# A fused attention, scan and attention kernel: double-buffered norms between the phases, and the middle of an attention step rearranged

## What was changed

In attention, the product with v and the task of a step move from behind the second block of scores to between the first and the second; ScalarE does the context eviction, then the task, and then the step's second exponential. The four max tasks are one step later. In `between`, the loops are unrolled, the small tiles of the norm (`RowNorm`, otherwise as `Norm`), `xn`, `xT`, `bc` and two PSUM banks are doubled, all loads of `nt` are issued at the start into 8 buffers, the scaling of `xn` goes to ScalarE and the addition of the beta row to GpSimd, two passes replace four in the node's norm, and the Exp and Ln of softplus stand once at the end, for four batches, after Relu and Abs taken group by group.

```diff
-    tasks = {10: ("mix_prev", 0), 4: ("max", 1), 12: ("max", 2), 20: ("max", 3), 28: ("max_next", 0)}
+    tasks = {10: ("mix_prev", 0), 5: ("max", 1), 13: ("max", 2), 21: ("max", 3), 29: ("max_next", 0)}
...
             b_order.append(("exp", step, 0))
-            b_order.append(("exp", step, 1))
             task = task_at(step, ffn)
...
+            b_order.append(("exp", step, 1))
...
-                    if i == 1 and step >= 2:
+                    if i == 0 and step >= 2:
                         pe_pv(pe, u, p, step - 2, rb.count(u, kind, ("exp", step - 2, 1)))
-                    elif i == 1 and kind != "first":
+                    elif i == 0 and kind != "first":
...
-                    if i == 1 and task in rb.held(kind):
+                    if i == 0 and task in rb.held(kind):
                         pe_task(pe, u, p, kind, task)
...
                 act_exp(act, u, kind, step, 0)
-                act_exp(act, u, kind, step, 1)
-                task = task_at(step, ffn)
-                if task in rb.held(kind):
-                    act_task(act, u, p, kind, task)
                 if step == 1 and kind != "first":
                     act_ctx(act, u - 1, 3)
                 elif step in (9, 17, 25):
                     act_ctx(act, u, step // 8 - 1)
+                task = task_at(step, ffn)
+                if task in rb.held(kind):
+                    act_task(act, u, p, kind, task)
+                act_exp(act, u, kind, step, 1)
...
+class RowNorm:
...
+    def shifts(self, nc, dve, j):
+        nc.vector.scalar_tensor_tensor(out=self.shift[j % 2][:, :], in0=self.mean_var[j % 2][:, :, 0], scalar=-1.0,
+                                       in1=self.rdev[j % 2][:, :], op0=ALU.mult, op1=ALU.mult
+                                       ).then_inc(self.shift_ready, 1)
...
 def between(...):
...
             def _(pe):
+                if add_node:
+                    turn_node(0)
+                    turn_node(1)
+                if scan:
+                    pe.wait_ge(w_loaded, 16)
+                for j in range(NG):
                     if x_ln:
                         pe.wait_ge(x_normed, j + 1)
+                        wait(pe, xT_copied, j - 1)
...
+                    if add_node and j + 2 < NG:
+                        turn_node(j + 2)
                     if scan:
                         pe.wait_ge(xT_copied, j + 1)
+                        wait(pe, taken, j)
...
             def _(dve):
...
+                def add(j):
+                    at = j % 2
+                    node_ln.inverse(nc, dve, j)
...
+                    for t in range(4):
+                        op = nc.vector.scalar_tensor_tensor(
+                            out=scaled[at][:, t, :], in0=tiles(t), scalar=node_ln.mean_var[at][:, t, 0:1],
+                            in1=gb[:, 0, :], op0=ALU.subtract, op1=ALU.mult)
...
+                    dve.wait_ge(biased, j + 1)
+                    for t in range(4):
+                        row = xres[:, 4 * j + t, :]
+                        op = nc.vector.scalar_tensor_tensor(
+                            out=row, in0=scaled[at][:, t, :], scalar=node_ln.rdev[at][:, t:t + 1], in1=row,
+                            op0=ALU.mult, op1=ALU.add)
...
+                for j in range(NG):
+                    more = j + 1 < NG
+                    if add_node and more:
+                        node_variance(j + 1)
                     if x_ln:
+                        if not add_node and more:
+                            x_variance(j + 1)
+                        x_scale(j)
+                        if add_node and more:
+                            add(j + 1)
+                            x_variance(j + 1)
+                    else:
+                        add(j)
                 if scan:
+                    for b in range(B):
+                        dve.wait_ge(log_ready, b + 1)
+                        delta = scan["delta"][:, b * S:(b + 1) * S]
+                        nc.vector.tensor_tensor(delta, delta, mag[:, b, :], ALU.add)
...
             def _(act):
+                def normalise(j):
...
+                    for t in range(4):
+                        op = nc.scalar.activation(xn[j % 2][:, t, :], xres[:, 4 * j + t, :], ACT.Identity,
+                                                  scale=x_ln.rdev[j % 2][:, t:t + 1], bias=x_ln.shift[j % 2][:, t:t + 1])
...
+                def take(j):
...
+                    nc.scalar.activation(scan["delta"][:, j * HALF:(j + 1) * HALF], banks[:, delta_bank, :], ACT.Relu)
+                    nc.scalar.activation(mag[:, b, half * HALF:(half + 1) * HALF], banks[:, delta_bank, :], ACT.Abs)
...
+                for j in range(NG):
+                    more = j + 1 < NG
+                    if add_node and more:
+                        node_ln.root(nc, act, j + 1)
+                    if x_ln:
+                        if not add_node and more:
+                            x_ln.root(nc, act, j + 1)
+                        normalise(j)
+                        if scan and j > 0:
+                            take(j - 1)
+                        if add_node and more:
+                            x_ln.root(nc, act, j + 1)
+                        copy_turned(j)
+                if scan:
+                    take(NG - 1)
...
+                    for b in range(B):
+                        nc.scalar.activation(mag[:, b, :], mag[:, b, :], ACT.Exp, scale=-1.0).then_inc(emag_ready, 1)
+                    act.wait_ge(ones_ready, 2)
+                    for b in range(B):
+                        act.wait_ge(emag_ready, b + 1)
+                        nc.scalar.activation(mag[:, b, :], mag[:, b, :], ACT.Ln, bias=ones[:, :]).then_inc(log_ready, 1)
```

More of the change, by code:

```diff
@@ L1093, in _, with __init__, variance, root @@
                 sp.wait_ge(s.node_stored, cnt(units, 16, 16))
+class RowNorm:
+    def __init__(self, ph, name, eps):
+        self.eps = eps
+        two = lambda n, shape: [ph.sb(f"{name}_{n}{k}", shape) for k in range(2)]
+        self.stats, self.mean_var, self.var_eps = two("stats", [P, 4, 6]), two("mean_var", [P, 4, 2]), two("var_eps", [P, 4])
+        self.dev, self.rdev, self.shift = two("dev", [P, 4]), two("rdev", [P, 4]), two("shift", [P, 4])
+        self.stats_done = ph.sem(f"{name}_stats_done")
+        self.aggr_done = ph.sem(f"{name}_aggr_done")
+        self.var_ready = ph.sem(f"{name}_var_ready")
+        self.dev_ready = ph.sem(f"{name}_dev_ready")
+        self.rdev_ready = ph.sem(f"{name}_rdev_ready")
+        self.shift_ready = ph.sem(f"{name}_shift_ready")
+    def variance(self, nc, dve, tiles, j):
+        at = j % 2
+        for t in range(4):
+            last = nc.vector.bn_stats(self.stats[at][:, t, :], tiles(t))
+        last.then_inc(self.stats_done, 1)
+        dve.wait_ge(self.stats_done, j + 1)
+        for t in range(4):
+            last = nc.vector.bn_aggr(self.mean_var[at][:, t, :], self.stats[at][:, t, :])
+        last.then_inc(self.aggr_done, 1)
+        dve.wait_ge(self.aggr_done, j + 1)
+        nc.vector.tensor_scalar(self.var_eps[at][:, :], self.mean_var[at][:, :, 1], self.eps, None,
+                                ALU.add).then_inc(self.var_ready, 1)
+    def root(self, nc, act, j):
+        act.wait_ge(self.var_ready, j + 1)
+        nc.scalar.activation(self.dev[j % 2][:, :], self.var_eps[j % 2][:, :], ACT.Sqrt).then_inc(self.dev_ready, 1)
+    def inverse(self, nc, dve, j):
+        dve.wait_ge(self.dev_ready, j + 1)
+        nc.vector.reciprocal(self.rdev[j % 2][:, :], self.dev[j % 2][:, :]).then_inc(self.rdev_ready, 1)
+        dve.wait_ge(self.rdev_ready, j + 1)
+    def shifts(self, nc, dve, j):
+        nc.vector.scalar_tensor_tensor(out=self.shift[j % 2][:, :], in0=self.mean_var[j % 2][:, :, 0], scalar=-1.0,
+                                       in1=self.rdev[j % 2][:, :], op0=ALU.mult, op1=ALU.mult
+                                       ).then_inc(self.shift_ready, 1)
 def between(nc, banks, xres, ident, tag, nodes=None, ln_gb=None, add_node=False, to_nodes=False, scan=None,
@@ L1101, in between @@
         ph = Phase(nc, ctx, tag)
[L1102 to L1114, removed]
+        if add_node:
+            gb = ph.sb("gb", [P, 2, C])
+            nt = ph.sb("nt", [P, NG, HALF])
+            scaled = [ph.sb(f"scaled{k}", [P, 4, C]) for k in range(2)]
+            node_ln = RowNorm(ph, "node_ln", 1e-6)
+            loaded = [ph.sem(f"loaded{j}") for j in range(NG)]
+            turned, scaled_ready, biased, x_ready = (ph.sem(n) for n in ("turned", "scaled_ready", "biased", "x_ready"))
+        x_ln = RowNorm(ph, "x_ln", 1e-5) if to_nodes or scan else None
+        if x_ln:
+            xn = [ph.sb(f"xn{k}", [P, 4, C]) for k in range(2)]
+            xT = [ph.sb(f"xT{k}", [P, HALF]) for k in range(2)]
+            x_normed, xT_done, xT_copied = (ph.sem(n) for n in ("x_normed", "xT_done", "xT_copied"))
+        const = ph.sem("const")
+        stored = [ph.sem(f"stored{k}") for k in range(2)]
```

(185 more changed lines are left out.)

72 lines of the change are left out of this document (12 added, 60 removed).

## The program it belongs to

```python
def _L0_attn_a_ref(x, ...):       # 16 heads of 8, q and k normalised, softmax, projection
    ...
def _L0_ffn_ref(inputs, ...):
    nodes = {-1: inputs}
    for c in range(6):
        ...
        o = _mha(q, k, v, Wq[c], Wk[c], Wv[c], Wo[c])
        nodes[c] = act_w[c] * o + q
    return _layernorm(nodes[5], ln_g, ln_b)

def _L0_attn_b_ref(x, W_in, W_out, ...):
    u, delta, BC = jnp.split(x @ W_in.T, 3, axis=-1)
    u = conv(u)                    # four taps along the sequence
    delta = jax.nn.softplus(delta)
    def step(h, xt):
        ...
        h = h * jnp.exp(d_t[:, :, None] * A_T[None]) + b_t[:, None, :] * u_t[:, :, None]
        y = jnp.einsum('bdn,bn->bd', h, c_t)
        return (h, y)
    ...
    return (y + u * D_param) @ W_out.T

x = x + _L0_attn_a_ref(_layernorm(x), ...)
x = x + _L0_ffn_ref(_layernorm(x), ...)
x = x + _L0_attn_b_ref(_layernorm(x), ...)
x = x + _L0_ffn_ref(_layernorm(x), ...)
```

## Where the time went without the edit

| what | value |
|---|---|
| time, median of 3 runs | 6307.44 us (6303.2 to 6307.76) |
| profiled execution: its time, and its span | 6312.05 us, 6310.1 us |
| busy: TensorE, VectorE, ScalarE, GpSimd | 90%, 83%, 69%, 23% |
| row maxima of the two ffn attentions (VectorE): busy, idle ahead of them | 3799.6 us, 583.1 us (556.2 of it for TensorE) |
| exponentials of the same (ScalarE): busy, idle ahead of them | 2977.4 us, 700.7 us (679.1 of it for TensorE) |
| enter_scan on VectorE: first and last instruction | starts at 3303.13 us, ends at 3424.48 us |
| enter_ffn2: first statistics to the last eviction's end | 3925.79 to 3954.56 us |
| leave: first statistics to the end of the span | 6261.71 to 6310.1 us |

### One profiled run, no edit

How to read it: one execution, slowest core, us unless ns; L and a number is a source line. 1 busy time by engine, 2 the same in 40 slices (tenths; PEclk the granted TensorE clock), 3 DMA queues, 4 the chain that set the end, 5 groups by cost and what they waited for, 6 DMA issues and landing times. The chain is left out here.

```text
span 6310.1 us, 106443 instructions
## 1 busy us (share of the span) xinstructions
PE 5690.0 (90%) x40132; PEld 1743.5 (28%) x40132; DVE 5244.1 (83%) x8871; ACT 4382.2 (69%) x5129; POOL 1422.3 (23%) x1634
## 2 busy tenths in 40 slices
PE   4699994999999999999984787699999999999996
PEld 4122221222222222222221222122222222222221
DVE  4789875988888888888856999688888888888885
ACT  2377771777777777777764565377777777777774
POOL 0122111122122112212202875121222122122210
PEclk8799995999999999999996999799999999999997
DMA  3443322443344344344410000433443443344341
GB/s 126 66 74 64 55 45 59 87 88 63 84 91 71 73 91 90 62 82 91 72 39 21 0 1 7 88 64 80 90 75 71 90 91 64 81 90 80 68 78 48
DMA packets 260641, 435.35 MB, mean 69 GB/s; under 512 B 80304, under 2 KB 101936, under 8 KB 259120
## 3 DMA queue, kind: packets, MB, share of 16 engines
q1 hardware_dynamic: 260144, 428.70, 34.5%
HBM read 168.96 MB, written 47.86 MB: 34 GB/s over the span
## 5 line engine op out<-in xcount | busy, mean ns | idle before, releaser
L847 DVE TENSOR_REDUCE ffn_half_max<-banks 128x1 f32<-128x512 f32 x6144 | 3799.6, 681 | 583.1 <-PE banks L600 556.2
L721 ACT ACTIVATE ffn_probs<-banks 128x1024 f32<-128x1024 f32 x3072 | 2977.4, 1021 | 700.7 <-PE banks L617 679.1
L617 PE MATMUL banks<-ffn_q_stack,ffn_k_stack 64*128 64x512 bf16 (+1 forms) x12288 | 2435.0, 379 | 42.3 <-DMA ffn_q_stack<-ffn_max_rows 11.1
L600 PE MATMUL banks<-ffn_k_stack,ffn_q_stack 64*128 64x512 bf16 x6144 | 2155.9, 386 | 63.6 <-DMA ffn_q_stack<-ffn_q_parts 57.3
L627 PE MATMUL banks<-ffn_probs,ffn_v 128*32 128x512 f32 x12288 | 1635.6, 605 | 0.0
L617 PEld LDWEIGHTS banks<-ffn_q_stack,ffn_k_stack 64*128 64x128 bf16 (+1 forms) x12288 | 728.7, 94 | 1544.4 <-ACT ffn_probs L721 1048.7
L600 PEld LDWEIGHTS banks<-ffn_k_stack,ffn_q_stack 64*128 64x128 bf16 x6144 | 572.0, 94 | 933.5 <-DVE ffn_half_max L847 687.1
L847 DVE TENSOR_REDUCE first_half_max<-banks 128x1 f32<-128x512 f32 x1024 | 634.5, 682 | 93.7 <-PE banks L600 91.0
L824 POOL CAST ffn_max_parts<-ffn_negmax 128x16 bf16<-128x16 f32 x192 | 38.0, 198 | 2795.0 <-DVE ffn_negmax L852 2751.9
L721 ACT ACTIVATE first_probs<-banks 128x1024 f32<-128x1024 f32 x512 | 497.8, 1021 | 159.3 <-PE banks L617 157.0
L617 PE MATMUL banks<-first_q_stack,first_k_stack 64*128 64x512 bf16 (+1 forms) x2048 | 410.3, 387 | 34.9 <-DMA first_q_stack<-first_max_rows 24.9
(11 more groups left out here) (227 smaller groups left out, 3772.3 us busy)
## 6 DMA issues: line engine op xcount, KB each, us to landing
ffn_k_stack<-ffn_k_parts SPq DMA_DIRECT2D x576, 128.0 KB
ffn_q_stack<-ffn_q_parts SPq DMA_DIRECT2D x576, 128.0 KB, 9.5
ffn_xk<-node_values SPq DMA_DIRECT2D x48, 512.0 KB, 4.5
ffn_xq<-node_values SPq DMA_DIRECT2D x48, 512.0 KB, 5.7
ffn_xv<-node_values SPq DMA_DIRECT2D x48, 512.0 KB, 7.3
ffn_oT<-ffn_ctx_sb SPq DMA_DIRECT2D x768, 32.0 KB, 2.3
ffn_xr<-node_values SPq DMA_DIRECT2D x48, 512.0 KB, 4.2
ffn_rspread<-reciprocals SPq DMA_DIRECT2D x192, 128.0 KB
```

The costliest lines, as they stand in the source:

```text
L600: nc.tensor.matmul(a_bank(key), qs[pa][rows, 4 * b + pair, qb * P:(qb + 1) * P], ks[pa][rows, 4 * b + pair, half * HALF:(half + 1) * HALF] ...
L617: return nc.tensor.matmul(out[:, b, :], ks[p][rows, at, kb * P:(kb + 1) * P], qs[p][rows, at, (g % 2) * HALF:(g % 2 + 1) * HALF], start=ma ...
L721: nc.scalar.activation(probs[:, at:at + 2, :], b_banks(key), ACT.Exp).then_inc(s.b_taken, 1)
L847: nc.vector.tensor_reduce(half_max[:, g % 2, r % 2, (r % 8) // 2, b, r // 8:r // 8 + 1], a_bank(key), AX.X, ALU.max, negate=True).then_inc ...
```

## Expected

VectorE's row maxima were taken to pace attention, and chains through single buffers the phases between. Savings of 33 + 14 + 8 less 4 lost in attention gave 51 us, from 6307 to 6256 us, range 6225 to 6285.

## Timing with the edit

The kernel needs nearly the same time, 0.17% less.

| | time | ratio to before, 95% interval |
|---|---|---|
| before, 19 runs | 6310.29 us (6303.2 to 6313.88) | |
| after, 19 runs | 6300.52 us (6288.49 to 6306.2) | 0.9983 [0.9976, 0.9990] |

What follows compares the result with a forecast made beforehand.

Steps and rivals of the forecast that it cites:

- The norms: Phases between attention parts: 33 us saved entering the scan, 14 entering the attention parts and 8 in the last phase.
- Entering the scan: Phase before the scan: eight groups with start and tail fall from 121 to 88 us, 33 saved.
- The last phase: Final phase, 48 us from its first statistics: loses about 1 us a group, 8 us saved.
- The two phases that enter an attention: Entering each attention part: double buffers and scaling on ScalarE cut a group from 3.4 to 2.4 us, 7 saved per phase.
- That is the same cycle, turned by half a step: Attention: TensorE's new order, repeated, equals the old and ScalarE's turns with it; attention loses 0 to 10 us, likeliest 4.
- They have steps to spare: Attention: only the max tasks move against the others, by one step, and have slack for it; no loss priced.
- The negations: Attention: 0.17 us negations of the maxima may leave the task gaps of steps 2 and 10; 0 to 10 us lost, likeliest 4.
- The rival that I priced: Attention: turned order breaks overlap at tasks, 56 units lose 1.2 us each, 67 us, giving about 6320; chance of slower 0.05.

## Review

### Why the prediction was right in sign and wrong in size

The forecast was 6256 us, 51 us faster, from 55 us gained in the norms and 4 us lost in attention. Measured were 6300.5 us beside 6310.3, faster by 0.17%. That lies within the 0.2% to which I had given a chance of 0.04; I had given 0.91 to more.

- **The norms, forecast 55 us in all: right in sum, and partly by luck.** With the new phases between and the old attention the kernel took 6255.9 us beside 6312.2, 56 us faster. The parts were off both ways, by the traces, which show some 52 us in these phases: 46.7 + 9.3 - 2.2 - 1.6. Entering the scan was forecast at 33 us and gave 46.7: the phase itself went from 121.4 to 84.1 us, with 24 table loads of 1.28 us cut to 3, and the scan's own start followed 9 us sooner, which I had not counted. The last phase was forecast at 8 and gave 9.3.
- **The two phases that enter an attention, forecast 14 us: wrong.** I took each group of four tiles to fall from 3.4 to 2.4 us with two buffers. It stayed at 3.43 us. Each of the two phases grew from 28.8 to 30.5 us, and the stretches that hold them by 2.2 and 1.6 us. I had not followed ScalarE's order: it scales a group (1.64 us), waits for TensorE (1.20), copies (0.60), and scales the next group only then, so a second buffer is never filled ahead.
- **"That is the same cycle, turned by half a step", forecast 4 us lost: the step that failed.** I held the new order of a step to be the old one turned by half a step, and so nearly free. This is the main cause of the missing 41 us: the attention lost 44.6 us, and 28 to 29 us of them come from one ring that did not turn. The orders of TensorE and ScalarE did turn alike, but the ring of three banks behind the row maxima did not. 128 tiles a unit are padded to 129 with an empty place, and the two tiles behind it find two banks. They used to be followed by two ordinary tiles; now the product with v and the k projection follow at once, VectorE has one tile of 0.62 us less for the pause of 3.24 us, and idles 2.53 us for 1.93 in 46 of the 48 units of the two long attentions; with the smaller loss in the other two that is 28.4 us in all. With the empty place moved half a step and nothing else, the changed kernel took 6271.9 us, 28.7 less. With the same two lines added to the kernel before, that one took 6339.7 us beside 6311.2, 28.5 more.
- **The other 16 us of the attention's loss: their cause stays open.** With the empty place moved the kernel took 6271.9 us, and 6255.9 us with the old attention. The typical long unit is the same in the two, 91.8 us. By the profiles the difference lies in the first attention (10.5 us, though the same code can differ by 8 us there) and, with 6 us, in the long ones, most of it in uneven waits of TensorE at step 16 of a unit for the rows of maxima: VectorE idles there for 4.3 to 4.9 us in all with the old order of a step, in three kernels, and for 9.2 to 14.2 us with the turned one, in four.
- **"They have steps to spare", of the four max tasks: not free, but no loss in the typical unit either.** With the empty place moved, putting these tasks, which turn the row maxima, back one step took 17.5 us off, from 6271.9 to 6254.4 us; in the changed kernel without that move, 12 us. By the median unit (91.82 to 91.64 us) some 9 us of the 17.5 lie in the long attentions, as 0.10 us less idle behind two of the four tasks. That is a gain on the kernel before (91.82 us), too. The rest is not settled: the profiles show 8 us of it in the first attention, but two executions with the same attention code differ by as much there (630.9 and 622.5 us for seven units). After the first profile I took it that the rows arrive too late because the tasks stand later; the waits at step 16 did not shrink when the tasks went back.
- **The negations, forecast at 4 of a possible 10 us lost: no cost seen.** With only the empty place moved, the typical unit is as long as before (91.82 us), though the negations are as exposed as in the change. The negation of 0.17 us was hidden before and shown after, but what it adds to VectorE's chain is about 0.1 us, twice a unit, and other small waits gave that back.

The rival that I priced, a loss of 1.2 us in each of 56 units by broken overlap, was of the right kind: it came to 44.6 / 56 = 0.8 us. It did not outweigh the norms, so the sign held.

### What to carry to other kernels

- Before calling a reordering neutral by symmetry, list everything that has a phase in the loop: rings, their padding, and waits counted from the loop's start. A ring whose size does not divide the tiles of a round is one place short once a round; put that place where the consumer has tiles in hand, never right ahead of a pause of the producer. Here its position alone was worth 28.5 us in one kernel and 28.7 us in the other.
- A second buffer helps only if some engine's program order lets the next item start before the last is finished. Read that order of each engine before you price the overlap.
- When a change has two parts, run each alone: a gain of 56 and a loss of 45 us looked like a change that does almost nothing.

### What the runs showed of the hardware

Some small operations of VectorE took up to eleven times as long beside GpSimd. The timeline of both engines, after, entering the scan, first a group in which GpSimd was idle:

```profile
3334.56 0.17 DVE L1121 TENSOR_SCALAR ter_scan_node_ln_var_eps<-er_scan_node_ln_mean_var 128x4 f32<-128x4 f32 x1
...
3349.24 1.15 POOL L1388 TENSOR_TENSOR enter_scan_bc_parts<-enter_scan_bc_rest,enter_scan_bc_parts 64x512 bf16<-64x512 f32 x1
...
3349.76 1.88 DVE L1121 TENSOR_SCALAR ter_scan_node_ln_var_eps<-er_scan_node_ln_mean_var 128x4 f32<-128x4 f32 x1
3350.36 1.26 POOL L1373 TENSOR_TENSOR xres<-xres,enter_scan_gb 128x512 f32<-128x512 f32 x1
3351.55 0.17 DVE L1130 RECIPROCAL enter_scan_x_ln_rdev<-enter_scan_x_ln_dev 128x4 f32<-128x4 f32 x1
```

The addition of eps on 128x4 took 1.88 us, and 0.17 us with GpSimd idle; it ended at 3351.64, as GpSimd's addition ended at 3351.62. In the last phase four operations on 128x128 took 4.09 us where they take 1.14, beside GpSimd's additions of the beta row. Not every operation was slowed: just before, beside the same additions, four on 128x128 that read PSUM took their usual 1.13 us. So part of the work moved to GpSimd was probably paid back on VectorE, but no run here varied this. The Trainium skill, Advanced Engine Details and Errata, section VectorE Performance Modes, says that VectorE's second SBUF port is shared with GpSimd, and that GpSimd's instructions and those of VectorE that use both ports block each other. The rows fit that, if the slowed operations used both ports, which no run here shows.
